# Fourteen products of ones ahead of the first transposes: a two-layer kernel on one Trainium2 core

## The chip, the core and the metric

The kernel runs on one core of one Trainium2 chip, with batch 4, 1024 positions and 128 channels, all in 32-bit floating point. The metric is the device time of one execution in microseconds (us), taken as the median of several runs. Lower is better. Engines are named as in the profile: PE is TensorE's matrix multiplication, PEld its weight loads, DVE is VectorE, ACT is ScalarE, POOL is GpSimd, SP is the queue that issues most DMAs.

## The reference, cut to what matters

```python
def reference(...):                       # x: (4, 1024, 128)
    xn = _layernorm(x)
    x = x + _L0_attn_ref(xn, ...) + _L0_ffn_ref(xn, Wg, W1, W2, W3)
    xn = _layernorm(x)
    return x + _L1_attn_ref(xn, Wq, Wk, Wv) + _L1_ffn_ref(xn, Wg, ...)

def _L0_attn_ref(x, ...):                 # a state-space filter, by Fourier transforms
    Kf = rfft(_s4d_kernel(...)); y = irfft(rfft(x) * Kf)[:, :length]
    return layernorm(x + y + x * D) * ln_w + ln_b

def _L0_ffn_ref(x, Wg, W1, W2, W3):       # the best 2 of 8 experts for each token
    gate_logits = einsum('bsd,ed->bse', x, Wg)
    gating = softmax(where(in_top_2(gate_logits), gate_logits, -inf))
    return einsum of (silu(x W1) * (x W2)) W3 with gating
```

The second layer is full attention with a softmax over the queries' axis and eight experts of 512 hidden units, all of them for all tokens. Its products fill most of the time, and the change doesn't touch them.

## The kernel before

The kernel is written engine by engine: each engine has one program, and the engines meet at semaphores that are counted. The order on each engine is the order of the code. The 4096 rows of x are 32 tiles of 128, in 8 groups of 4.

The start of the kernel finds, for each token, its two experts and its place in a list of slots sorted by expert. The SP queue first issues a few small loads, among them the gate's weights `wg0_sb` (L469), then the 8 groups of rows (L471). GpSimd fills four tiles: `blank` with zeros, `ident` with zeros, `before` and `ones` with ones, the last three counted by `pool_step` (L632 to L634), and then makes `ident` the identity (L636).

TensorE begins (L1834) with a wait for the identity and for `wg0_sb`, and multiplies `ones` with `wg0_sb` into bank 4. Then for each group g it waits for its rows, transposes its four tiles into bank g % 2 (L1848), and after that multiplies the transposed rows of the group before, which ScalarE has copied to `xt`, with `wg0_sb`: four products of 8 columns, the raw gate logits (L1842). In the profile a 32-bit product is two records and a transpose is one. Behind group 1 stands one 128x128 product for the query and key weights (L1852).

Beside that, VectorE takes mean and variance of each group (L957, L960). After group 3 ScalarE takes the square root of the first sixteen variances (L690) and then alternates between normalising a group and copying a transposed one (L695, L685). A second square root follows group 7's copy; VectorE then has the scales and, once the last logits are there (L1093), chooses the two experts of each token (L1097 to L1111).

TensorE meanwhile does the first three spectra (L1869, 512 columns a product), then counts the tokens of each expert (L1880, L1884, L1885). ScalarE copies the counts, normalises the last two groups and takes an exponential; VectorE works out the slots (L1115 to L1158). GpSimd waits for that and scatters the rows to `x_slots` in DRAM by 64 indirect DMAs (L643).

VectorE goes on to the tables for the filter, TensorE to the remaining spectra. From about 131 us the experts of the first layer run in chunks of 512 slots: turn the rows, two products up (L1829 to L1831), one down (L1948). The second chunk needs all scatters. Bank 3 of `ps` is not written before the fourth spectrum.

Of the kernel before, what the change touches and what calls it, by code (L numbers as in the profile page):

```python
# [16 lines left out]
P = 128  # L17
# [24 lines left out]
STATIC_PAIRS = MIN_PAIRS - 2  # L42
TURNS = 1 + 2 * STATIC_PAIRS + 4
PER_CHUNK, EARLY = 6, 12
SM = 8
BLOCKS = 4
POSITION_BANK = (0, 1, 2, 3, 4, 5, 7, 3)
# [43 lines left out]
def program(nc, x, state_params, log_dt, skip, ln_w, wg0, w0, lag_row, prefix,  # L91
            dft_fwd, dft_inv, wqk_t, wv, wg1, gate_bias, w1_1, b1, w2_1, b2, out):
    ctx = ExitStack()
    with ctx:
# [3 lines left out]
        def sem(name):  # L98
            return ctx.enter_context(nc.semaphore(name))
# [33 lines left out]
        def tmp(name, shape, dt=F32):  # L133
            return phase.enter_context(nc.sbuf_tensor(name, shape, dt))
# [28 lines left out]
        ones = tmp("ones", [P, P])  # L163
# [76 lines left out]
        v_lo = tmp("v_lo", [P, 2, G, P], F32R)  # L240
        sm = tmp("sm", [P, SM, 4])
        phase.close()
# [16 lines left out]
        ps = ctx.enter_context(nc.psum_tensor("ps", [P, 8, W], F32))  # L259
# [21 lines left out]
        pool_step = sem("pool_step")  # L281
# [112 lines left out]
        def all_chunks(engine, body):  # L394

            body(0, 0, 0, 3, 0)
            for i in range(STATIC_PAIRS):
                body(2 * i + 1, i, 1, 3, 2 * i + 1)
                body(2 * i + 2, i + 1, 0, 3, 2 * i + 2)
            engine.wait_ge(slots_done, 3)  # L400
            n = engine.value_load(pairs[0:1, 0:1], min_val=1, max_val=MAX_PAIRS - MIN_PAIRS + 1)
            q, k = 2 * STATIC_PAIRS + 1, STATIC_PAIRS
            with engine.Fori(0, n) as i:
                body(i * 2 + q, i + k, 1, 3, None)
                body(i * 2 + (q + 1), i + (k + 1), 0, 3, None)
            for i in range(2):
                body(n * 2 + (q + 2 * i), n + (k + i), 1, 3 - 2 * i, q + 2 * i)
                body(n * 2 + (q + 2 * i + 1), n + (k + i + 1), 0, 2 - 2 * i, q + 2 * i + 1)
            return n * 2 + (q + 3), n + (k + 2)
# [274 lines left out]
        def _(act_e):  # L684
# [130 lines left out]
            def weights_high(n):  # L815
                _, _, col, cols = pieces1[n]
                act_e.wait_ge(wst1_in[n % STAGES], 16 * (n // STAGES + 1))
                copy(w_hi[:, col:col + cols], wst1[:, n % STAGES, 0:cols]).then_inc(w1_hi_done, 1)
# [86 lines left out]
            def softmax_exp(n):  # L905
                act_e.wait_ge(max_done, n + 1)
                nc.scalar.activation(prob[:, n % 2], ps[:, 2 * (n % 2):2 * (n % 2) + 2].rearrange("p a w -> p (a w)"), ACT.Exp,
                                     bias=sm[:, n % SM, 1:2], scale=SCALE, accum_out=sm[:, n % SM, 2:3]).then_inc(exp1_done, 1)

# [21 lines left out]
        def _(dve):  # L931
# [440 lines left out]
            def weights_low(n):  # L1372
                _, _, col, cols = pieces1[n]
                dve.wait_ge(w1_hi_done, n + 1)
                tt(w_lo[:, col:col + cols], wst1[:, n % STAGES, 0:cols], w_hi[:, col:col + cols].bitcast(F32), sub).then_inc(w1_lo_done, 1)
# [154 lines left out]
            def gate_shift(batch):  # L1530
                gw, _, s0, _, _, s0_wide, _ = gate_parts(batch)
                dve.wait_ge(logits1_read, BATCHES[batch][1])
                v = step.mark(nc.vector.reduce_max(s0, gw, AX.X))
                need(v)
                tt(gw, gw, s0_wide, sub).then_inc(gate_soft, 1)
# [208 lines left out]
            def row_max(n):  # L1744
                s = n % SM
                dve.wait_ge(s_done, n + 1)
                v = step.mark(nc.vector.reduce_max(sm[:, s, 0:1], ps[:, 2 * (n % 2):2 * (n % 2) + 2].rearrange("p a w -> p (a w)"), AX.X))
                need(v)
                ts(sm[:, s, 1:2], sm[:, s, 0:1], -SCALE, None, mul).then_inc(max_done, 1)
# [32 lines left out]
            def inverse_sum(n):  # L1782
                dve.wait_ge(exp1_done, n + 1)
                nc.vector.reciprocal(sm[:, n % SM, 3:4], sm[:, n % SM, 2:3]).then_inc(inverse_done, 1)

            def attention_sum(k):
# [5 lines left out]
                for i in range(2):  # L1792
                    b, t = divmod(2 * k + i, G)
                    rows_ = xn[:, t * B + b, 0:P]
                    stt(rows_, ps[:, 7, i * P:(i + 1) * P], sm[:, (2 * k + i) % SM, 3:4], rows_, mul, add).then_inc(attended_done, 1)

# [27 lines left out]
        def _(pe):  # L1824
            mm = nc.tensor.matmul
# [5 lines left out]
                return mm(dst, a_hi, b_hi, start=False, stop=last)  # L1831


            pe.wait_ge(ident_done, 1)  # L1834
            pe.wait_ge(wg0_in, 16)
            mm(ps[:, 4, P:P + E], ones[:], wg0_sb[:], start=True, stop=True).then_inc(wsum_done, 1)
# [67 lines left out]
            for a in range(HG):  # L1904
                block = slice(a * LO, (a + 1) * LO)
                for i in range(HG):
                    last = mm(ps[:, a, 0:2 * P], place[block, (3 - i) * LO:(7 - i) * LO],
                              k_out[block, :, a * LO + i * G:a * LO + (i + 1) * G],
                              start=(i == 0), stop=(i == HG - 1))
# [74 lines left out]
            final_chunk, _ = all_chunks(pe, chunk_products)  # L1984
# [287 lines left out]
```

## Time and profile before

| | us |
|---|---|
| median of 3 runs | 823.89 |
| lowest and highest | 822.11, 825.13 |
| span of the profiled execution | 820.2 |
| TensorE busy in it | 757.8 (92%) |
| VectorE busy | 658.9 (80%) |
| ScalarE busy | 550.4 (67%) |
| GpSimd busy | 146.5 (18%) |

The span goes from the first to the last instruction of one profiled execution; the page gives no further time of that execution, and the runs' times hold what lies around it too. Busy time of TensorE says how long products were under way, not how fast they went. The column PEclk is the clock that was granted to TensorE, as a share of 2.4 GHz; 0.50 is 1.2 GHz. There is no record of it before about 30 us, and the views show 1.00 there whatever it was, so that in this stretch only the durations of the same kind of instruction tell the clock.

### The profile page before, as it was taken

How to read it: one execution, taken by the hardware profiler on the slowest of the kernel's cores; microseconds unless marked ns; L12 is line 12 of the kernel's file. 1: busy time of each engine (PE TensorE's matmuls, PEld its weight loads, DVE VectorE, ACT ScalarE, POOL GpSimd, SP SyncE). 2: the span in 40 equal slices, each digit the busy share in tenths (PEclk: the TensorE clock that was granted, in tenths of full speed). 3: DMA queues.
4: the chain of work that ended last, by engine and by line, in shares of the span. 5: the costliest groups of instructions: out<-in, count | busy, mean ns of one | idle time of the engine just before them, and what ended most of it. 6: DMA issues, size and time to landing. Idle time of an engine off the chain costs nothing.

```text
span 820.2 us, 11626 instructions
## 1 busy us (share of the span) xinstructions
PE 757.8 (92%) x3893; PEld 615.2 (75%) x3893; DVE 658.9 (80%) x1558; ACT 550.4 (67%) x939; POOL 146.5 (18%) x138
## 2 busy tenths in 40 slices
PE   6956366999999998999999999999999999999998
PEld 6624255888888645868788878887888887999997
DVE  7699767899937689998799889976777778877775
ACT  5833123344434368898999899889999997665663
POOL 0067775000000254643044000000000000000000
PEclk9978659899999999999999999999999999999999
DMA  8834582689876512413033112211211210000000
GB/s 251 347 104 137 185 285 90 200 250 289 291 223 195 163 40 70 86 54 89 15 102 81 40 38 59 47 43 44 55 45 49 52 27 0 14 14 20 14 20 27
DMA packets 81274, 85.15 MB, mean 104 GB/s; under 512 B 7361, under 2 KB 59841, under 8 KB 80961
## 3 DMA queue, kind: packets, MB, share of 16 engines
q1 hardware_dynamic: 77120, 76.04, 31.3%
q0 software_dynamic: 4096, 8.40, 3.5%
q8 instruction: 30, 0.49, 0.2%
q14 instruction: 28, 0.22, 0.1%
HBM read 59.12 MB, written 25.30 MB: 103 GB/s over the span
## 4 chain that ended last, share of the span: by engine, by line
PE 75%; POOL 9%; DVE 8%; issue 4%; ACT 3%; DMA 1%; SPq 0%; DVEq 0%; POOLq 0%
PE ps L1829 19%; PE ps L1831 18%; PE ps L1830 18%; POOL x_slots L643 9%; PE ps L1948 6%; PE ps L2024 3%; PE ps L2171 3%; DVE hid_lo L1755 2%; PE ps L1842 1%; PE ps L1927 1%; PE ps L2198 1%; PE ps L1869 1%; PE ps L1848 1%; DVE xn L1436 1%; ACT L880 1%
## 5 line engine op out<-in xcount | busy, mean ns | idle before, releaser
L1755 DVE TENSOR_TENSOR hid_lo<-hid,hid_hi 128x512 fp32r<-128x512 f32 x256 | 175.3, 686 | 52.1 <-ACT hid_hi L881 49.5
L880 ACT ACTIVATE hid<-ps,b_sb 128x512 f32<-128x512 f32 x256 | 177.7, 694 | 36.7 <-PE ps L1831 18.8
L881 ACT ACTIVATE hid_hi<-ps,b_sb 128x512 fp32r<-128x512 f32 x256 | 176.0, 688 | 0.0
L1829 PE MATMUL ps<-hid_hi,w_lo 128*128 128x512 f32 x256 | 102.1, 399 | 5.4 <-DVE hid_lo L1755 5.2
L1829 PE MATMUL ps<-xt_hi,w_lo 128*128 128x512 f32 x256 | 102.4, 400 | 1.5 <-DVE xn L1428 1.5
L1831 PE MATMUL ps<-xt_hi,w_hi 128*128 128x512 f32 x256 | 99.9, 390 | 0.0
L1831 PE MATMUL ps<-hid_hi,w_hi 128*128 128x512 f32 x256 | 99.8, 390 | 0.0
L1830 PE MATMUL ps<-xt_lo,w_hi 128*128 128x512 f32 x256 | 99.8, 390 | 0.0
L1830 PE MATMUL ps<-hid_lo,w_hi 128*128 128x512 f32 x256 | 99.8, 390 | 0.0
L792 ACT ACTIVATE act<-ps 128x512 f32<-128x512 f32 (+1 forms) x57 | 34.0, 596 | 81.6 <-PE ps L1831 81.6
L643 POOL DMA_INDIRECT x_slots<-xn,slot x64 | 71.4, 1115 | 62.6 <-DVE expert_of L1158 43.4
L665 POOL DMA_INDIRECT u_both<-y_slots,slot x56 | 65.0, 1160 | 84.9 <-DVE hid_lo L1755 69.3
L1829 PEld LDWEIGHTS ps<-hid_hi,w_lo 128*128 128x128 f32 x256 | 48.0, 188 | 24.1 <-DVE hid_lo L1755 14.1
L1948 PEld LDWEIGHTS ps<-wd,hid 128*128 128x128 f32 (+1 forms) x456 | 57.9, 191 | 4.2 <-DVE hid L1268 0.6
L1268 DVE TENSOR_TENSOR hid<-act,ps 128x512 f32<-128x512 f32 (+1 forms) x57 | 39.0, 684 | 26.9 <-ACT act L792 26.0
L1948 PE MATMUL ps<-wd,hid 128*128 128x128 f32 (+1 forms) x456 | 59.7, 275 | 0.4 <-DVE hid L1268 0.4
L685 ACT ACTIVATE pt_hi<-ps 128x512 fp32r<-128x512 f32 x64 | 35.0, 598 | 35.3 <-PE ps L2171 35.3
L1829 PEld LDWEIGHTS ps<-xt_hi,w_lo 128*128 128x128 f32 x256 | 48.1, 188 | 11.7 <-DVE xn L1428 1.9
L1831 PEld LDWEIGHTS ps<-xt_hi,w_hi 128*128 128x128 f32 x256 | 48.1, 188 | 10.4
L1831 PEld LDWEIGHTS ps<-hid_hi,w_hi 128*128 128x128 f32 x256 | 48.0, 188 | 10.4
L1829 PE MATMUL ps<-xct_hi,wc 128*128 128x512 f32 (+1 forms) x114 | 50.2, 440 | 5.9 <-issue 3.1
L1830 PEld LDWEIGHTS ps<-xt_lo,w_hi 128*128 128x128 f32 x256 | 48.2, 188 | 9.1
(337 smaller groups left out, 1543.9 us busy)
## 6 DMA issues: line engine op xcount, KB each, us to landing
gate_row<-gates_dram SPq DMA_DIRECT2D x64, 256.0 KB, 4.8
wc<-w_split SPq DMA_DIRECT2D x57, 256.0 KB, 3.7
w_split<-wc SPq DMA_DIRECT2D x8, 768.0 KB, 4.1
x_slots<-prod SPq DMA_DIRECT2D x11, 512.0 KB, 9.7
xc<-x_slots SPq DMA_DIRECT2D x19, 256.0 KB, 4.3
y_slots<-yo SPq DMA_DIRECT2D x19, 256.0 KB, 4.1
wst<-w SPq DMA_DIRECT2D x16, 256.0 KB, 4.7
wd<-w SPq DMA_DIRECT2D x19, 192.0 KB, 3.1
```

The lines of the kernel that those rows point to most:

```text
L643: nc.gpsimd.indirect_dma_start(x_slots, bass.IndirectOffsetOnAxis(ap=slot[:, k, t:t + 1], axis=0), rows_of_tile(t), None).then_inc(block_i ...
L665: nc.gpsimd.indirect_dma_start(dst, None, y_slots, rows_of).then_inc(signal, 16)
L685: copy = lambda dst, src: nc.scalar.activation(dst, src, ACT.Copy)
L792: nc.scalar.activation(act[0:f, r], ps[0:f, r], ACT.Silu).then_inc(act_done, 1)
L880: nc.scalar.activation(hid1[:, u % 4], ps[:, u % 4], ACT.Gelu_apprx_tanh, bias=b1_sb[:, u:u + 1])
L881: nc.scalar.activation(hid1_hi[:, u % 4], ps[:, u % 4], ACT.Gelu_apprx_tanh, bias=b1_sb[:, u:u + 1]).then_inc(hid1_done, 1)
L1268: tt(hid[0:f, j], act[0:f, r], ps[0:f, 2 + r], mul).then_inc(hid_done, 1)
L1755: tt(hid1_lo[:, u % 4], hid1[:, u % 4], hid1_hi[:, u % 4].bitcast(F32), sub).then_inc(hid1_lo_done, 1)
L1829: mm(dst, a_lo, b_hi, start=first, stop=False)
L1830: mm(dst, a_hi, b_lo, start=False, stop=False)
L1831: return mm(dst, a_hi, b_hi, start=False, stop=last)
L1948: last = mm(ps[:, 4 + s, tokens], hid[0:f, j, tokens], wd[0:f, s, j * P:(j + 1) * P], start=(j == 0 and t == 0), stop=(j == J0 - 1 and t = ...
```

## The change

TensorE's program gets a wait and a loop ahead of its first product. The wait is for the three tiles counted by `pool_step`, of which `ones` is the last. The loop multiplies `ones` (128x128) with itself fourteen times into the first 128 columns of bank 3. Nobody reads that bank before the fourth spectrum overwrites it. Nothing else changes.

```diff
+WARM_UP = 14
...
+            pe.wait_ge(pool_step, 3)
+            for _ in range(WARM_UP):
+                mm(ps[:, 3, 0:P], ones[:], ones[:], start=True, stop=True)
             pe.wait_ge(ident_done, 1)
             pe.wait_ge(wg0_in, 16)
             mm(ps[:, 4, P:P + E], ones[:], wg0_sb[:], start=True, stop=True).then_inc(wsum_done, 1)
```

TensorE's instructions at the start, before, with what each waits for (`group_in0` is counted up by the DMA of group 0's rows; the profile's rows leave numbers in names out, so `wg0_sb` is `wg_sb` there):

```order
L1836 MATMUL ps<-wg0_sb,ones 128x8 [waits wg0_in,ident_done]
L1848 MATMUL ps<-ident,xn 128x128 [waits group_in0]
L1848 MATMUL ps<-ident,xn 128x128 x3
L1848 MATMUL ps<-ident,xn 128x128 [waits group_in1]
L1848 MATMUL ps<-ident,xn 128x128 x3
```

The same place in the changed kernel:

```order
L1837 MATMUL ps<-ones 128x128 [waits pool_step]
L1837 MATMUL ps<-ones 128x128 x13
L1840 MATMUL ps<-wg0_sb,ones 128x8 [waits wg0_in,ident_done]
L1852 MATMUL ps<-ident,xn 128x128 [waits group_in0]
L1852 MATMUL ps<-ident,xn 128x128 x3
```

The fourteen products stand ahead of everything on TensorE; the rest keeps its order and its waits, four lines further down in the code.

## Rows read from the trace of the kernel before

**Rows 1.** Timeline, TensorE: start, us, engine, line, operation, idle before and releaser.

```profile
4.71 0.56 PE L1836 MATMUL ps<-wg_sb,ones 128*128 128x8 f32 x2 [4.71 <-DMA wg_sb<-wg]
6.40 1.12 PE L1848 MATMUL ps<-ident,xn 128*128 128x128 f32 x4 [1.12 <-DMA xn<-x]
7.84 1.11 PE L1848 MATMUL ps<-ident,xn 128*128 128x128 f32 x4 [0.33 <-DMA xn<-x]
...
14.08 1.71 PE L1842 MATMUL ps<-wg_sb,prod 128*128 128x8 f32 x8
```

**Rows 2.** Chain of waits in order of time: start, us, engine, line, count.

```profile
8.96 0.43 PE ps L1852 x2
9.38 1.51 PE ps L1842 x8
10.89 0.95 PE ps L1848 x4
...
27.32 7.01 PE ps L1869 x12
...
137.88 2.77 DMA xc<-x_slots
...
151.95 0.89 PE ps L1948 x8
```

**Rows 3.** Timeline, TensorE's weight loads for the spectra (PEld).

```profile
29.87 0.34 PEld L1869 LDWEIGHTS ps<-xn,acc 128*128 128x128 f32 x1 [0.52 <-issue]
...
30.73 0.20 PEld L1869 LDWEIGHTS ps<-xn,acc 128*128 128x128 f32 x1 [0.52 <-issue]
...
31.16 0.19 PEld L1869 LDWEIGHTS ps<-xn,acc 128*128 128x128 f32 x1 [0.24 <-issue]
```

**Rows 4.** Stretches: us, PE busy (records), PEclk, DMA share, GB/s.

```profile
48.90:51.20 2.30, 0.00 (x0) 1.00 0.20 61
51.20:57.60 6.40, 0.00 (x0) 0.50 0.28 102
70.10:75.10 5.00, 0.00 (x0) 1.00 0.11 39
95.80:99.00 3.20, 3.17 (x30) 0.50 0.61 203
99.00:101.20 2.20, 2.17 (x38) 1.00 0.91 275
108.20:117.50 9.30, 9.30 (x32) 0.50 0.80 256
144.50:150.20 5.70, 5.70 (x15) 0.50 0.24 81
150.20:200.00 49.80, 49.80 (x316) 1.00 0.86 262
```

**Rows 5.** Timeline of the other engines, columns as in rows 1.

```profile
1.54 0.20 POOL L634 MEMSET ones<- 128x128 f32 x1
...
11.50 0.31 ACT L690 ACTIVATE rstd<-mv,eps 128x16 f32<-128x16 f32 x1 [0.44 <-DVE mv L960]
...
11.87 0.60 ACT L685 ACTIVATE prod<-ps 128x512 f32<-128x512 f32 x1
...
24.14 0.60 ACT L685 ACTIVATE prod<-ps 128x512 f32<-128x512 f32 x1 [0.32 <-PE ps L1848]
...
24.96 0.25 DVE L942 RECIPROCAL rstd<-rstd 128x16 f32<-128x16 f32 x1 [1.80 <-ACT rstd L690]
...
27.45 0.42 DVE L1093 TENSOR_TENSOR tk<-ps,tk 128x256 f32<-128x256 f32 x1 [0.66 <-PE ps L1842]
...
33.39 0.43 DVE L1111 TENSOR_TENSOR tk<-tk 128x256 f32<-128x256 f32 x1
...
45.95 1.14 POOL L643 DMA_INDIRECT x_slots<-xn,slot  x1 [43.44 <-DVE expert_of L1158]
...
143.67 0.68 DVE L1263 TENSOR_TENSOR xct_lo<-ps,xct_hi 128x512 fp32r<-128x512 f32 x1
```

## The prediction

> **What bounds the kernel now.** The median of the runs is 823.9 us (822.1 to 825.1); the profiled execution has a span of 820.2 us. The page gives no other time of that execution, so about 3.7 us between span and median lie outside what the trace shows. I work out how many microseconds of the span the change moves and apply them to the median. The change touches only the first microseconds, so I read, in this order, the timeline of the first 30 us, the chain of waits from there to 151 us, and the stretches with TensorE's granted clock.
>
> In the timeline [rows 1] TensorE starts its first product at 4.71 us, when a small weight tile has landed, then waits for the rows of x: group 0 at 6.40, group 1 at 7.84. From there the chain of waits [rows 2] stays on TensorE until 34.33: four transposes 0.95 us and eight records of tiny products (8 columns each, a weight load of 128 columns ahead of each) 1.51 us, so 2.46 us for each group of rows, up to the end of the last tiny products at 27.3, and then 7.01 us on twelve records of spectrum products. After a copy and a normalisation by ScalarE, and VectorE's slots, comes the first scatter on GpSimd at 45.95 [rows 5]. So TensorE does bound the start of the kernel, and it does so at a low clock. The clock has no record there, but durations tell: the first tiny products run at 0.213 us a record (0.43 for two of L1852 [rows 2]), where eight records of the expert stage, with a granted clock of 1.00 [rows 4], take 0.89, or 0.111 each [rows 2]; and the spectrum product's weight load falls from 0.34 to 0.20 us between 29.87 and 30.73 [rows 3]. So the clock is at its lower level, 1.2 GHz, until about 30.7 us, through 21 us in which TensorE is never idle for more than a fraction of a microsecond.
>
> **What it takes to raise the clock.** Stretches at 0.50 with dense products in them ended 3.2 us (95.8 to 99.0) and 5.7 us (144.5 to 150.2) after these products began; the stretches behind them are at 1.00 [rows 4]. The first spectrum product starts at 27.3, 3.4 us before 30.7 [rows 2, 3]: inside that spread. The 32-row products from 108.2 to 117.5 ran 9.3 us at 0.50 without a rise [rows 4]. It fell again 2.3 us after TensorE stopped at 48.9 (0.50 from 51.2), and was still at 1.00 5.0 us after it stopped at 70.1 [rows 4].
>
> **The change part by part.** *The fourteen products.* Each is two records, as L1852 is, so 28 records of 0.213 us: 6.0 us at the low clock. They may start when the tile of ones is written, 1.54 + 0.20 = 1.74 us [rows 5]; with the first weight load in front the stream runs from 1.9 to about 8.1 if the clock never rises. The rise should come 3.2 to 5.7 us after 1.9, at 5.1 to 7.6; I take the middle, 6.4. By then 4.3 / 0.213 = 20 records are done, and the other 8 take 8 x 0.111 = 0.9 us: the stream ends near 7.2 (6.6 to 7.8 over the spread). Until 4.71 TensorE was idle, and until 6.40 it had one tiny product, so about 4.3 us of the stream are free. The part behind 6.40 delays the transposes of group 0 by 0.8 us, but group 1 was not there before 7.84 [rows 1], so at the high clock (0.95 / 2 for four transposes) TensorE has caught up with group 1's arrival. If the clock doesn't rise, nothing hides that part: this is the losing rival below. The bank written (3) is next used by the fourth spectrum, 30 us later: nothing. The new wait, for three memsets, is shorter than the old ones behind it: nothing. No instruction on another engine and no DMA is added.
>
> *What the high clock is worth.* The clock is up from 6.4, and the last work of the kind that kept it up ends near 7.2 to 8.6 (the query-key product). If transposes and tiny products don't count, which 21 us at the low clock say [rows 1, 3], it falls 2.3 to about 5 us later, between 9.5 and 13. In that time: group 1's transposes to 8.4, the query-key product to 8.6, the tiny products of group 0 (8 x 0.111 = 0.9) to 9.5, group 2's transposes to 10.0, its predecessor's tiny products to 10.9, group 3's transposes to 11.4. Before, TensorE was at 14.08 when the tiny products of group 2 began [rows 1]. They can't begin at 11.4 now: they need ScalarE's copy of group 2, which stands behind the first square root, and that waits for VectorE's statistics at 11.50 [rows 5]. The copy starts then at 11.87 and lands at 12.47. So the gain is capped at 14.1 - 0.2 (the first weight load ahead of 14.08) - 12.5 = 1.4 us, and it is reached even if the clock falls at 10. From there the old pace of 2.46 us per group holds, since ScalarE's own pace is 2.13 (it sat idle 0.32 of each 2.45 us, as ahead of its copy at 24.14 [rows 5]). The tiny products end at 27.3 - 1.4 = 25.9.
>
> *The spectra.* Twelve records, 0.86 us apart at the low clock and 0.43 at the high one (29.87, 30.73 and 31.16 [rows 3]), take 5.1 + r/2 us, where r is the time from their start to the rise. With r = 3.4 that gives 6.8 for the 7.01 measured [rows 2]. The new r is a fresh draw from 3.2 to 5.7, middle 4.4: 7.3 us, and they end at 33.2 against 34.33. The other condition for the next step is VectorE's choice of experts, from 27.45 to 33.8 [rows 5], which moves with the tiny products to 32.4 and isn't late. So 1.1 us against this one profile, and 1.4 against a typical run before, whose r would also have the middle value. I take 1.3.
>
> *What is left of it downstream.* The copy, the normalisation, the slots, the scatters and VectorE's tables behind the slots are in program order and were each waiting for their predecessor, so they move as a block. Two paths meet at 140 us. The scatters end in the landing of the second chunk at 140.65 [rows 2]. The other path is VectorE's: it is at work until its low half of that chunk at 143.67 [rows 5], and that is the later one. Both begin behind the same slots, so both move. From 144.5 on TensorE is the bound to the end and nothing stretches or shrinks. I found nothing fixed in time on the way: the first scatter also waits for blanks to be stored, but what ended its wait was VectorE's last slot value [rows 5]. Each burst of TensorE on the way that starts at the low clock varies by (5.7 - 3.2) / 2 = 1.2 us whatever the kernel: that is noise, about what the three runs before differ by, and it goes into the range.
>
> The sum: 823.9 - 1.3 = 822.6 us, a gain of 0.16%.
>
> One rule of the Trainium skill bears on this. TensorE: Matmul & The Clock Gate, section "Part 4: PE-mode transpose", says that transposes don't count as activity for the clock gate the way products do. By that rule the bought clock is lost again under the transposes, and the sum is the one above; were they to count, it would be that of the second rival.
>
> **The rivals.** *Nothing rises, slower.* The fourteen products end at 8.1 without a rise. Against it: the longest wait in the trace, 5.7 us, is shorter than 6.2. For it: the margin is only 0.5 us, and products of 128 columns with a weight load each are thinner work than the 512-column ones. Then group 0's transposes run from 8.1 to 8.9 and group 1's start at 8.9 instead of 7.84; all that TensorE does up to 34.33 is 1.05 us late, and the time is 823.9 + 1.0 = 824.9. It decides at a rise later than about 8 us.
>
> *The clock holds.* If transposes and tiny products, which didn't raise the clock, hold it once it is up, TensorE stops being the bound. VectorE sat idle 1.80 us for ScalarE's second square root at 24.96 and 0.66 us for the tiny products at 27.45 [rows 5]; both vanish and no more, since its own work ends there: 2.46 us, and the spectra at 5.1 us are no longer late (another 0.2). Time 823.9 - 2.6 = 821.3. For it: the clock stayed at 1.00 for up to 5.0 us in which TensorE did nothing at all, and here it never stops for long. Against: tiny products keep the array streaming for 8 columns in every 128 of weight load.
>
> *The gain is swallowed.* The 1.3 us are there at 46 us and gone at 144, through a clock that rises later in a burst or a contended scatter (single ones take 0.96 to 1.55 us). Time 823.9. For it: many bursts with a spread as large as the gain; against: no systematic reason.
>
> **How the numbers follow.** Forecast (822.6, own range 821.6 to 823.4) 0.53; clock holds 0.18; swallowed 0.16; nothing rises 0.10; something larger that I don't see, 0.03. The range takes in 821.3 and 824.9 and the noise of a median of few runs below the first: 820.7 to 824.9. About 0.5%, 4.1 us, is what a measurement of this kernel can tell from no change. No case reaches it: the best gain found is 2.6 us, the worst loss 1.0. I leave 0.04 for faster (the holding clock with lucky bursts behind it), 0.02 for slower, 0.94 for the same.
>
> **What would show it.** In the changed kernel's profile: 28 records of the new line from 1.9 us, with a spacing that goes from 0.213 to 0.111 us at 5.1 to 7.6; the query-key pair at 0.22 instead of 0.43; the tiny products of group 2 starting at 12.5; later groups again 2.46 us apart (by the second rival 1.3 to 2.1); the tiny products ending at 25.9; the first scatter near 44.7; the first up product of the second chunk near 143. A first scatter at 47 would be the losing rival, one at 45.9 with an early 12.5 would show a mistake in the spectra. The forecast is wrong if the spacing never changes, or if the time moves by more than 3 us.

## The result

The changed kernel takes 821.5 us (median of 16 runs, 819.2 to 824.1) against 823.8 us (16 runs, 822.1 to 825.4). The ratio is 0.9973, with a 95% interval from 0.9965 to 0.9982: 2.3 us faster, or 0.27%. That is clear of noise: with sixteen runs each the interval is 0.7 us to either side, so the 0.5% that I had called the least measurable change was too coarse. The prediction was 822.6, with a range from 820.7 to 824.9.

The page of the changed kernel (its span, the granted clock in 40 slices, and the shares of the chain that ended last):

```profile
span 820.9 us, 11682 instructions
...
PEclk8888658899999999999999999999999999999999
...
PE 77%; DVE 15%; ACT 4%; issue 2%; DMA 1%; SPq 0%; DVEq 0%
```

The span of this one execution, 820.9 us, is longer than that of the one before, 820.2. The medians differ the other way, because the two profiles are of unequal executions. In nearly every run on record the span is 1.8 us under the run's time (1.75 to 1.99). So the profile before is of an execution of about 822.0 us, as fast as the fastest of its sixteen runs, and that of the changed kernel is of one of 822.7, the third slowest of its sixteen. What the profile does show is the start. TensorE's timeline (start, us, engine, line, operation, count, idle before and what ended it), to be held against [rows 1]:

```profile
1.79 5.72 PE L1837 MATMUL ps<-ones 128*128 128x128 f32 x28 [1.79 <-POOL ones L635]
...
7.49 1.07 PE L1852 MATMUL ps<-ident,xn 128*128 128x128 f32 x8
8.40 0.39 PE L1856 MATMUL ps<-wqk_sb 128*128 128x128 f32 x2
8.81 1.06 PE L1846 MATMUL ps<-wg_sb,prod 128*128 128x8 f32 x8
...
12.05 1.06 PE L1846 MATMUL ps<-wg_sb,prod 128*128 128x8 f32 x8 [0.41 <-ACT prod L686]
12.97 0.63 PE L1852 MATMUL ps<-ident,xn 128*128 128x128 f32 x4
13.44 1.62 PE L1846 MATMUL ps<-wg_sb,prod 128*128 128x8 f32 x8
...
15.80 1.82 PE L1846 MATMUL ps<-wg_sb,prod 128*128 128x8 f32 x8
```

Stretches with TensorE's busy time, its records, the granted clock, the DMA share and GB/s; before about 6.7 us no clock is recorded and 1.00 says nothing:

```profile
1.80:6.70 4.90, 4.90 (x23) 1.00 0.55 150
6.70:13.50 6.80, 6.36 (x57) 1.00 1.04 277
13.50:27.10 13.60, 13.60 (x57) 0.50 1.02 396
122.80:129.50 6.70, 4.67 (x23) 1.00 0.15 49
129.60:136.40 6.80, 6.07 (x14) 0.50 0.40 125
```

The fourteen products run from 1.79 to 7.51 us and the clock rises at 6.7, within them. It stays up for 6.8 us, to 13.5, and falls while TensorE is at the transposes and tiny products. In that time one group's transposes and tiny products take 1.39 us (12.05 to 13.44), not 2.46. The tiny products of group 2 start at 12.05 instead of 14.08, those of group 3 at 13.44 instead of 16.54.

The other engines in the changed kernel, to be held against [rows 5]:

```profile
11.21 0.31 ACT L691 ACTIVATE rstd<-mv,eps 128x16 f32<-128x16 f32 x1 [0.49 <-DVE mv L961]
11.43 1.06 ACT L686 ACTIVATE prod<-ps 128x512 f32<-128x512 f32 x2
...
22.70 0.25 DVE L943 RECIPROCAL rstd<-rstd 128x16 f32<-128x16 f32 x1
...
24.55 0.42 DVE L1094 TENSOR_TENSOR tk<-ps,tk 128x256 f32<-128x256 f32 x1
...
42.85 1.14 POOL L644 DMA_INDIRECT x_slots<-xn,slot  x1 [40.35 <-DVE expert_of L1159]
...
100.47 0.96 DVE L1175 TENSOR_TENSOR wc<-wraw,wc 128x768 fp32r<-128x768 f32 x1 [5.65 <-ACT wc L686]
104.09 0.96 DVE L1175 TENSOR_TENSOR wc<-wraw,wc 128x768 fp32r<-128x768 f32 x1 [2.67 <-ACT wc L686]
...
145.03 0.68 DVE L1264 TENSOR_TENSOR xct_lo<-ps,xct_hi 128x512 fp32r<-128x512 f32 x1
```

The chain of waits of the changed kernel, behind the tiny products (before: the spectra from 27.32 to 34.33 [rows 2]):

```profile
21.02 3.21 PE ps L1846 x16
24.23 6.78 PE ps L1873 x12
31.02 0.69 PE ps L1884 x4
```

ScalarE's square root comes at 11.21 (VectorE was through with the statistics 0.3 us sooner in this execution). VectorE's second set of scales starts at 22.70 and waits for nobody, where it had waited 1.80 us. The choice of experts starts at 24.55 instead of 27.45, the spectra end at 31.0 instead of 34.3, and the first scatter is issued at 42.85 instead of 45.95: 3.1 us earlier.

At 145 us this lead is gone in this execution: VectorE's low half of the second chunk is at 145.03, 1.4 us later than before. The stretch from 129.6 to 136.4 is at 0.50. The clock fell in the gap ahead of the first chunk's products, and they ran at the low level; in the profile before they ran at the high one.

### The profile page after: what moved, and what is told of

It is laid out like the page before. It is cut to its first block, busy times and chain, and to the rows that moved or that the text cites. A ratio compares the mean times of both kernels' runs of the same rounds, so it can differ in the third digit from the quotient of the medians.

```text
span 820.9 us, 11682 instructions
## 1 busy us (share of the span) xinstructions
PE 761.9 (93%) x3921; PEld 619.0 (75%) x3921; DVE 658.9 (80%) x1558; ACT 549.0 (67%) x939; POOL 142.5 (17%) x138
## 4 chain that ended last, share of the span: by engine, by line
PE 77%; DVE 15%; ACT 4%; issue 2%; DMA 1%; SPq 0%; DVEq 0%
PE ps L1830 19%; PE ps L1832 19%; PE ps L1831 19%; PE ps L1952 6%; PE ps L2028 3%; PE ps L2175 3%; DVE hid_lo L1756 2%; PE ps L1922 1%; PE ps L1911 1%; PE ps L1846 1%; PE ps L2202 1%; PE ps L1931 1%; DMA wraw<-w 1%; PE ps L1873 1%; DVE xn L1437 1%
## 5 line engine op out<-in xcount | busy, mean ns | idle before, releaser
L644 POOL DMA_INDIRECT x_slots<-xn,slot x64 | 67.3, 1052 | 59.6 <-DVE expert_of L1159 40.4
```

Of the source, the lines that this page charges most:

```text
L644: nc.gpsimd.indirect_dma_start(x_slots, bass.IndirectOffsetOnAxis(ap=slot[:, k, t:t + 1], axis=0), rows_of_tile(t), None).then_inc(block_i ...
```

## The experiments

Each kernel was timed beside the kernel before. "Before" in these comparisons is 823.7 us for the first four (35 runs), 823.1 for the next four and 823.3 for the last two (18 runs each). I give the ratio with its interval where it matters. My theory after the result: the gain is the raised clock, worth 3 us at the first scatter, and VectorE is the bound behind it. The rivals: the gain comes from TensorE being occupied early, whatever it does; or TensorE still bounds the start and more is to be had.

The 3 us are those of one profile, and a fortunate one. Two of the experiments below, e5 and e6, have the very same start up to the first scatter. It is issued there at 44.34 and 45.01 (e5 first; the last row is VectorE's choice of experts in e5):

```profile
44.34 1.14 POOL L644 DMA_INDIRECT x_slots<-xn,slot  x1 [41.83 <-DVE expert_of L1159]
...
45.01 1.14 POOL L644 DMA_INDIRECT x_slots<-xn,slot  x1 [42.51 <-DVE expert_of L1159]
...
25.74 0.42 DVE L1094 TENSOR_TENSOR tk<-ps,tk 128x256 f32<-128x256 f32 x1 [0.66 <-PE ps L1846]
```

In e5 the clock was high from 5.4 to 12.2 and in e6 from 6.6 to 13.5, and the tiny products ended at 25.6 and 25.7. VectorE still waited 0.66 and 0.53 us for them, and the spectra ended after VectorE's choice: there TensorE still bounded the start. The old start was profiled twice too, with the first scatter at 45.95 (before) and 46.92 (e9). The means, 44.1 for three profiles and 46.4 for two, are 2.4 us apart. So the theory holds as to the clock, and as to VectorE only for some of the executions, the changed kernel's profile and that of e7 among them.

### Thin products in the same number (e1)

```diff
-                mm(ps[:, 3, 0:P], ones[:], ones[:], start=True, stop=True)
+                mm(ps[:, 3, 0:E], ones[:], ones[:, 0:E], start=True, stop=True)
```

> The fourteen products of ones keep their 28 records and weight loads but stream 8 columns instead of 128; nothing else changes. Clock theory: products that thin don't raise the granted clock (the tiny products between 8 and 27 us did not), so no gain: the 28 records run 0.2 us apart until about 7.7, group 0's transposes are about 1 us late, the tiny products end at 28.0 to 28.4 and the first spectra still see the clock rise near 30 us; time 823.8 to 825, ratio to before 1.000 to 1.0015. Head-start theory (the gain comes from TensorE being occupied early, whatever it does): the same gain as the change, about 821.5, tiny products ending near 24.2.

Measured: 825.3 us (12 runs), ratio 1.0019 (1.0008 to 1.0030). TensorE's timeline in it:

```profile
1.79 6.14 PE L1837 MATMUL ps<-ones 128*128 128x8 f32 x28 [1.79 <-POOL ones L635]
...
8.22 1.95 PE L1852 MATMUL ps<-ident,xn 128*128 128x128 f32 x8
...
10.38 1.72 PE L1846 MATMUL ps<-wg_sb,prod 128*128 128x8 f32 x8
...
28.38 4.61 PE L1873 MATMUL ps<-xn,acc 128*128 128x512 f32 x5
```

The 28 records last 6.1 us, as long as the fourteen full products would at the low clock, and nothing rises: group 0's and 1's transposes start at 8.22, the tiny products stay at 1.71 us a group, the spectra start at 28.38. This is the losing rival of the prediction, played out: it cost 1.6 us where 1.0 was worked out, and 0.3 us more than the 825 at which the range of this experiment ended. So occupying TensorE isn't what helps, and the same number of records without the clock makes the kernel slower. The change is a bet that pays 2.3 us in the median when the clock rises and costs 1 to 1.6 us when it doesn't. It rose in all five profiles that start with fourteen full products, 3.0 to 5.5 us after the first of them.

### Seven (e2), twenty (e8), twenty-eight (e3)

```diff
-WARM_UP = 14
+WARM_UP = 7
```

> Seven products of ones instead of fourteen: 14 records of 0.213 us, from 1.8 to about 5.0 us, then idle until 6.4. Clock theory: in the trace before, the clock rose 3.2 to 5.7 us after dense work began, so 3.1 us of it raise the clock rarely or never: no gain and no loss, since it ends before the rows of x land; 823.3 to 824.0. If the number of products didn't matter: 821.5.

> Twenty products of ones instead of fourteen: the stream ends near 8.7 instead of 7.5 us. Clock theory: the rows of group 1 wait 1.3 us more, but the clock holds a window longer in more of the runs, and the tiny products of group 2 still wait for ScalarE: 821 to 822, no worse than fourteen. If each product beyond the rise costs its own time: 822.5.

> Twenty-eight products of ones instead of fourteen. Clock theory: the clock rises at 5 to 7.6 us as with fourteen, the other 35 to 40 records run 0.111 us apart, the stream ends near 10.5, 3 us later than with fourteen; the transposes of groups 0 to 3 start 3 us late at the high clock, which then holds to 15 to 17 us. The tiny products of group 2 start near 14 instead of 12.05, ScalarE's first normalisation is 1 to 2 us later. Gain partly lost: 822 to 823.5. If the longer high clock is worth more than the delay: under 821.

| products | stream ends, us | clock high, us (in the profile) | first scatter, us | median | ratio (interval) |
|---|---|---|---|---|---|
| 7 | 5.2 | 5.8 to 9.1 | 44.57 | 823.6 | 1.000 (0.999 to 1.0011) |
| 14 | 7.5 | 6.7 to 13.5 | 42.85 | 821.5 | 0.9973 (0.9965 to 0.9982) |
| 20 | 8.3 | 5.5 to 15.8 | 43.78 | 822.5 | 0.9993 (0.9985 to 1.0002) |
| 28 | 11.0 | 7.5 to 21.1 | 45.60 | 822.9 | 0.9985 (0.9976 to 0.9994) |

The scatter column is of one profile each; since the same start gave 42.85 to 45.01, it doesn't rank the rows of the table, and the ratios do.

Seven gave nothing over 12 runs. In the profiled execution the clock did rise, for a short time only, in the stretches of that profile:

```profile
5.80:9.10 3.30, 2.15 (x18) 1.00 1.04 299
9.30:29.50 20.20, 20.20 (x85) 0.50 1.06 379
```

The mean granted clock of the runs hints at how often that was so. It is 0.945 to 0.956 in six of them, the profiled one's 0.952 among these, and 0.963 to 0.967 in the other six, as it mostly is before. The mean counts the time ahead of the first record as full clock, so an early rise, followed by a recorded low stretch, lowers it. If that reading is right, the clock rose in half the runs, and even these were no faster (median 824.0 against 823.6): a rise as short as this one bought nothing.

With twenty-eight the stream is in the way of the rows: the first transposes wait for it to end.

```profile
1.79 9.22 PE L1837 MATMUL ps<-ones 128*128 128x128 f32 x56 [1.79 <-POOL ones L635]
...
10.99 1.07 PE L1852 MATMUL ps<-ident,xn 128*128 128x128 f32 x8
```

But the clock held, over 10 us with nothing but transposes, tiny products and one query-key product:

```profile
7.50:21.10 13.60, 12.93 (x112) 1.00 1.08 352
21.20:25.00 3.80, 3.55 (x16) 0.50 1.05 408
```

Twenty came out at 822.5, outside what I expected (821 to 822) and at the value of its rival, that each product beyond the rise costs its own time. Its profile doesn't show that cost: VectorE's choice of experts starts at 24.65, for 24.55 with fourteen. So why twenty is worse in the median is open. Twenty-eight came out inside its range, and there the delay is seen: the choice of experts starts at 26.90. Fourteen lies between a stream too short to keep a raised clock and one that delays the rows.

### Transposes instead of products (e4)

```diff
-            for _ in range(WARM_UP):
-                mm(ps[:, 3, 0:P], ones[:], ones[:], start=True, stop=True)
+            pe.wait_ge(ident_done, 1)
+            for _ in range(2 * WARM_UP):
+                nc.tensor.transpose(ps[:, 3, 0:P], ones[:], ident[:])
```

> Instead of fourteen products of ones, twenty-eight transposes of the tile of ones into the same bank (28 records, after the identity is ready). If transposes don't count for the clock, as the low clock through the first 27 us suggested: no rise, the stream lasts from 2.3 to about 8 us, and the time is 824 to 825. If transposes of 128 columns back to back raise the clock as products do: the rise is in the trace before 8 us and the time is near 821.5 to 822.

Measured: 821.0 us (12 runs), ratio 0.9973 (0.9961 to 0.9985), the same as the change. The timeline and the stretches (no clock is recorded before 5.1 us):

```profile
2.41 4.56 PE L1838 MATMUL ps<-ident,ones 128*128 128x128 f32 x28 [2.41 <-POOL ident L637]
...
6.95 0.63 PE L1853 MATMUL ps<-ident,xn 128*128 128x128 f32 x4
```

```profile
2.40:5.10 2.70, 2.69 (x13) 1.00 0.40 94
5.10:15.40 10.30, 8.37 (x75) 1.00 1.01 288
```

Twenty-eight transposes took 4.56 us, which at the 0.213 us of the low clock would have been 6.0: the clock rose among them, at 5.1, and then stayed up to 15.4, 8.4 us after the last of them. So transposes back to back raise the clock as products do. The Trainium skill says that the full clock doesn't engage for transposes (TensorE: Matmul & The Clock Gate, section "Part 4: PE-mode transpose"); here the measurement decides. So it wasn't transposes as such that kept the clock low through the first 27 us before. What is left is the mixture, four transposes in every twelve records, and the other eight with 8 columns each; the first experiment shows that thin products alone raise nothing either.

### Two more products behind each group (e7)

```diff
                 if g >= 1:
                     logits(g - 1)
+                if g >= 2:
+                    for _ in range(2):
+                        mm(ps[:, 3, 0:P], ones[:], ones[:], start=True, stop=True)
```

> The changed kernel, with two products of ones more behind the tiny products of each group from the second on, so that the clock stays high up to the spectra. My corrected theory, that with the fourteen products VectorE (its own work up to 22.6 us, then its scales and the choice of experts) has become the bound of the start: the first scatter moves by 0.5 us at most against the changed kernel's 42.9, time 821 to 821.6. The prediction's second rival read the other way (TensorE still bounds, another 1 to 2 us to be had): under 820.5.

Measured: 820.7 us (6 runs), ratio 0.9979 (0.9964 to 0.9995); the intervals of this and of the change lie over each other. The median lies just under the 821 to 821.6 expected and above the 820.5 of the other reading. In the profile the clock was high from 7.3 to 21.0, and still the first scatter did not move (42.85 in the changed kernel):

```profile
42.88 1.14 POOL L644 DMA_INDIRECT x_slots<-xn,slot  x1 [40.38 <-DVE expert_of L1159]
```

Most of the 7.5 us more of high clock went into the fillers themselves: the tiny products end 0.5 us earlier, at 23.7, and the spectra, slower this time, at 31.05. VectorE's choice of experts runs without a wait and ends at 31.05 too, as in the changed kernel's profile (31.02). So in these two profiles VectorE allows no earlier scatter; the median doesn't tell whether the fillers help in the executions in which TensorE still is the bound.

### Products in the waits around the first chunk (e5, e9)

The profile of the changed kernel had lost its lead in the gap ahead of the first chunk. This kernel fills that gap and the one behind it:

```diff
+            def keep_warm(n):
+                for _ in range(n):
+                    mm(ps[:, 7, 0:P], ident[:], ident[:], start=True, stop=True)
...
                     turn_inputs(1, 0, 1)
+                    keep_warm(14)
...
             turn_inputs(0, 0, 0)
+            keep_warm(8)
             pe.wait_ge(xct_lo_done, 1)
```

> The changed kernel, and TensorE also multiplies the identity with itself into the free bank 7 in two of its waits: 8 products between the first chunk's transposes and its first up product, 14 between the second chunk's transposes and its first up product. Clock theory, with the spread of single runs coming from when the clock falls in the gaps before the first two chunks: the clock stays high from 122 us on, the up products of chunk 2, of which 12 ran 0.43 instead of 0.23 us apart, save 2.4 us, the first chunk's in the runs where it was low as much: 818 to 819.5, and single runs differ less than the changed kernel's 819.2 to 824.1. Rival (VectorE sets the pace there and TensorE's clock is hidden): 821.5 and the same spread.

Measured: 818.8 us (6 runs, 816.9 to 821.6), ratio 0.9948 (0.9930 to 0.9965), the fastest kernel here. In the timeline the products of the identity end 0.4 us and 0.9 us before the work that they bridge to, so they delay nothing, and the second chunk's first up product takes 0.47 us, where it takes 0.76 in the changed kernel:

```profile
128.06 1.95 PE L1930 MATMUL ps<-ident 128*128 128x128 f32 x16
130.40 0.50 PE L1830 MATMUL ps<-xct_hi,wc 128*128 128x512 f32 x1 [0.39 <-DVE xct_lo L1264]
...
139.26 3.29 PE L1930 MATMUL ps<-ident 128*128 128x128 f32 x28
143.41 0.47 PE L1830 MATMUL ps<-xct_hi,wc 128*128 128x512 f32 x1 [0.86 <-issue]
```

```profile
121.40:150.00 28.60, 25.29 (x152) 1.00 0.36 105
```

The clock part of the expectation held: 2.7 us against the changed kernel by the medians, 2.1 by the ratios to the kernels timed beside them, for the 2.4 worked out. The spread did not shrink (4.7 us over 6 runs), so the gaps around the first chunk are not the only source of it. One more is in the profile: the clock fell again from 309.1 to 312.6 us, in the second layer, behind two short waits for VectorE. It did the same between 311 and 316 us in the profiles of e7, e9 and e10, and in none of the others.

Without the fourteen products at the start:

> The bridges of e5 (8 and 14 products of the identity in TensorE's waits around the first chunk) without the fourteen products at the start. If start and bridges are two separate places with the same mechanism, they add: 2.2 us from the start are missing, so 821 against 823.7 before, and the first scatter is back near 45.9 us. If the bridges only work because the start is early: 823 to 824.

Measured: 821.1 us (6 runs), ratio 0.9971 (0.9958 to 0.9984), first scatter at 46.92. The start is worth 2.3 us with the bridges and 2.3 without them by the medians (1.9 and 2.2 by the ratios): within the noise the two places add. The scatter is 1 us later than the 45.9 expected, with a late rise of the clock in the spectra, at 33.0.

### Filling the wait ahead of the 32-row products too (e6)

This is e5 with fillers ahead of and between the 32-row products, and with 22 and 6 products of the identity, in place of 14, ahead of and behind the second chunk's transposes (the diff leaves these two out):

```diff
+            pe.wait_ge(spectra_copied, 16)
+            for _ in range(24):
+                mm(ps[:, 3, 0:P], ident[:], ident[:], start=True, stop=True)
             pe.wait_ge(place_done, 1)
...
                     last.then_inc(k_t_done, 1)
+                for _ in range(4 if a == HG - 1 else 2):
+                    mm(ps[:, 7, 0:P], ident[:], ident[:], start=True, stop=True)
```

> As e5_bridges, and 24 products of the identity in the wait before the 32-row products, 2 behind each of their four parts and 4 behind the last, and 22 more behind the first chunk. Clock theory: the 32-row products (9.4 us low) take 6 to 7 us with their fillers, the following 128-row ones 7 instead of 9.3; the first chunk starts 4 to 5 us earlier, and then the second chunk's rows, which land near 137.6 us, are the bound: its first up product near 140 instead of 143 to 146. 816 to 818. Rival: 32-row products let the clock fall whatever stands between them, and the first chunk waits for the filler: 820 to 822.

Measured: 829.8 us (5 runs), ratio 1.0085 (1.0069 to 1.0101). The worst kernel, and a miss of both theories. The 32-row products took 9.37 us in one piece before and here take 17 us with their fillers:

```profile
108.01 2.76 PE L1914 MATMUL ps<-prod,place 32*128 32x256 f32 x8 [1.77 <-DVE place L1382]
110.70 1.22 PE L1920 MATMUL ps<-ident 128*128 128x128 f32 x4
111.85 3.78 PE L1914 MATMUL ps<-prod,place 32*128 32x256 f32 x8
115.56 1.22 PE L1920 MATMUL ps<-ident 128*128 128x128 f32 x4
```

```profile
98.90:108.90 10.00, 8.23 (x84) 1.00 0.92 349
109.10:129.40 20.30, 20.30 (x55) 0.50 0.55 184
```

The first chunk's first up product starts at 138.91, 8.6 us later than in the changed kernel (130.33), and the median is 8.3 us longer: the whole loss lies ahead of it.

Two things went wrong. The clock fell at 109.0, 1 us into the first part and before any filler between the parts had run, and with the fillers in it stayed low for 20.5 us. And eight 32-row records, which took 9.37 / 4 = 2.3 us in one stream, take 3.8 us at the same low clock once full products stand between the four parts (2.8 in the first part, half of which ran at the high clock). Each part works on its own 32 partitions. The starts of the records show where the time goes. Here they are 0.43 us apart throughout at the low clock. In the one stream of the kernel before, only the first and the last few are that far apart, and in between, from 110.0 to 115.2 us, they are about 0.22 us apart on average. My reading is that in one stream neighbouring parts overlap and a full product between them ends the overlap; a kernel with nothing but such a product between was not tried.

### Both (e10)

> e5_bridges and e7_hold together: fourteen products at the start, two more behind each group's tiny products, and the bridges. By the corrected theory e7's extra products add 0.3 to 0.8 us at most to e5: 818 to 818.8. If TensorE still bound the start: under 817.5.

Measured: 819.6 us (12 runs, 817.5 to 825.6), ratio 0.9960 (0.9943 to 0.9978): above the 818 to 818.8 expected, not better than the bridges alone, and with the widest spread. Four of the twelve runs lie at 821.5 and above, the other eight from 817.5 to 819.9. The profiled execution is one of the four, and shows a way to lose the gain:

```profile
14.74 0.94 PE L1861 MATMUL ps<-ones 128*128 128x128 f32 x4
...
17.90 1.20 PE L1861 MATMUL ps<-ones 128*128 128x128 f32 x4
```

```profile
46.69 1.14 POOL L644 DMA_INDIRECT x_slots<-xn,slot  x1 [44.18 <-DVE expert_of L1159]
```

Here the clock fell at 15.0 all the same. From then on the fillers cost 1.2 us a group at the low clock and hold up the tiny products; VectorE waits 1.51 us for these, and the scatter starts at 46.69, as late as if nothing had been done. In the profile of the kernel with these products and no bridges it had not fallen before 21.0. Fillers on the path are cheap only while the clock is up.

## Why the prediction was right, and where it wasn't

The sign and the range were right, and so was the mechanism, a raised clock that is lost again on the way. The gain was underrated: 2.3 us for 1.3. The own range of the forecast, 821.6 to 823.4, was missed by 0.1 us, and the rival "the clock holds" (821.3) lies nearer to what was measured.

- *The stream.* 28 records from 1.79 us, a rise at 6.7 and an end at 7.5, for 1.9, 6.4 and 7.2. Right. Over the five profiles with this stream the rise came at 4.8 to 7.3 us, always before the stream had ended; once, in e10, a little sooner than the 5.1 to 7.6 allowed.
- *The cap at group 2.* Tiny products held up by ScalarE's copy behind the square root: right. They start at 12.05, for 12.5, so TensorE is 2.0 us ahead there and not 1.4. Of the 0.6 us between, 0.4 is the earlier start and 0.2 the weight load that the prediction took off and that doesn't show.
- *The old pace from there.* This is the step that failed in the profile. It counted the high clock as gone once the cap was reached, because transposes were taken not to count. The clock was still up until 13.5, so that group 2's tiny products and group 4's transposes took 1.39 us and not 2.46. That is the other 1.1 us, and TensorE was 3.1 us ahead at the end of the tiny products instead of 1.4. In e5 and e6, with the same start, the step held: the old pace began with group 2's or group 3's tiny products, and all of them ended at 25.6 and 25.7, for 25.9. How long the clock stays up behind the stream varies. With fourteen products and no fillers behind them it was 5.3 to 6.0 us, with seven 4.0, with twenty and twenty-eight 7.5 and 10.1, and behind the transposes of e4 8.4. With TensorE at rest it stayed up 5.4 us at most in these profiles, so the longer ones show that the mixture can hold a clock that it doesn't raise.
- *VectorE as the bound.* The rival "the clock holds" named it, with 2.46 us at the choice of experts; it was 2.9 in the profile, and e7 confirms the limit. In e5 and e6 it wasn't reached.
- *The spectra.* 6.78 us with r near 3.0, for 7.3 with 4.4: a draw, and here luck. In e6 r was 4.8, in e9 5.9, a little beyond the 5.7 that the prediction had as the largest.
- *A block that moves as a whole.* Right as far as the medians tell: 2.4 us at the scatter between the means of the profiles, 2.3 in the time. In the one profile it didn't hold. Of its 3.1 us, 1.0 is gone by the 32-row products: VectorE's last half of the weights came at 104.09 for 106.15, and 0.6 us of that is the load, behind whose issue it started 8.3 us later instead of 7.7. The rest went to the clock: low in the first chunk. That such gaps decide is shown by e5. Neither loss need belong to the change, since the 7.7 was short (8.3, 8.2 and 9.2 in e5, e6 and e9) and the kernel before has the same gap.
- *The spread.* Over the 16 runs of the changed kernel time and mean granted clock go together: 824.1 us at 0.947, 819.2 and 819.7 at 0.958, correlation -0.82. The forecast's 1.2 us for each burst of TensorE is of that kind, and it is why single profiles of two kernels 2.3 us apart can stand the other way round. Between kernels this mean misleads: it is 0.954 in the changed kernel's profile and 0.966 in that before, because the low clock ahead of the first record counts as full. The prediction took the 3.7 us between span and median for time outside the trace; 1.8 us is that, and the rest is that its profile was of a fast execution.
- *The losing rival.* It did not happen in the change; e1 gives its price, 1.6 us for the 1.0 stated. The margin against it was thinner than stated: 5.7 us was taken as the longest wait for a rise, and in the changed kernel's profile the 128-row products that start at 116.62 waited 6.1, as long as the stream at the low clock lasts.

## What to carry to other kernels

When TensorE bounds a stretch at the low clock, a few microseconds of full-width products in a wait that is there anyway can raise it (here fourteen products did, in 4.8 to 6.0 us, and seven gave nothing); count what the next engine in line allows before expecting more, and stop where the data arrive. Look for gaps of 2 to 5 us ahead of dense stages everywhere in the kernel, not only at the start: here two such gaps in the middle were worth about as much as the start. Before reading a gain off one profile, look at a second one of the same code: here three with the same start lie 2.2 us apart at the first scatter. Put fillers only where they end before the wait does, and not inside a stream of 32-row products.

## What the runs showed of the hardware that I had not expected

- Twenty-eight transposes back to back raised the granted clock in 2.7 us after their start at 2.4, and it held 8.4 us behind them.
- 28 records of 8 columns, with full weight loads, ran 6.1 us and raised nothing; the tiny products behind them stayed at 1.71 us a group to 28.4 us.
- Once up, the clock held through up to 10.1 us of transposes and tiny products (11.0 to 21.1 in e3), a mixture that had never raised it in 21 us. With the same start it fell at 12.2, 13.5 and 13.5 in three profiles.
- Eight records of 32-row products on one block of 32 partitions took 2.3 us in one stream with the other blocks' and 3.8 us with two full products on either side, both at the low clock.
